# A batched convolution in fp16 halves: image differences taken before the normalisation instead of after it

**Profiler page.** How to read it: one execution, slowest core, us unless ns; L and a number is a source line. 1 busy time by engine, 2 the same in 40 slices (tenths; PEclk the granted TensorE clock), 3 DMA queues, 4 the chain that set the end, 5 groups by cost and what they waited for, 6 DMA issues and landing times.

```text
span 314.1 us, 9770 instructions
## 1 busy us (share of the span) xinstructions
PE 290.8 (93%) x3467; PEld 201.5 (64%) x3467; DVE 268.1 (85%) x358; ACT 224.3 (71%) x327; POOL 177.6 (57%) x338
## 2 busy tenths in 40 slices
PE   7957896995999999999999999999999999999990
PEld 4624575663766766666766677767777777776760
DVE  4699697989998999999999989898999999996221
ACT  3888686968696887879696969788787968570300
POOL 6338456493855657584929485665658493934000
PEclk9989999999999999999999999999999999999996
DMA  8868536679898998999898979999998958489505
GB/s 145 150 140 210 141 88 177 166 160 240 166 241 194 225 223 194 255 193 250 176 248 175 250 178 237 210 225 225 215 231 199 246 135 220 100 237 220 132 2 103
DMA packets 128255, 59.09 MB, mean 188 GB/s; under 512 B 122068, under 2 KB 122068, under 8 KB 128228
## 3 DMA queue, kind: packets, MB, share of 16 engines
q1 hardware_dynamic: 115204, 24.90, 42.1%
q0 software_dynamic: 9312, 33.04, 39.8%
q10 hardware_dynamic: 3712, 0.80, 1.4%
HBM read 12.88 MB, written 12.85 MB: 82 GB/s over the span
## 4 chain that ended last, share of the span: by engine, by line
PE 77%; DMA 6%; POOL 5%; DVE 5%; issue 3%; ACT 2%; DVEq 0%; POOLq 0%; ACTq 0%
PE ps_eo L858 23%; PE ps_x L858 19%; PE ps_s L858 18%; PE ps_y L858 13%; DMA xb<-xs 5%; POOL xn L748 2%; DVE xs L487 2%; POOL xb L718 1%; DMA wnat<-L_conv_weight 1%; DVE e L464 1%; PE ps_eo L822 1%; PE ps_x L822 1%; PE ps_stat L788 1%; DVE result L491 1%; ACT junk L322 1%
## 5 line engine op out<-in xcount | busy, mean ns | idle before, releaser
L718 POOL DMA_DIRECT2D xb<-xs x192 | 94.2, 497 | 56.2 <-DVE xs L487 52.8
L858 PE MATMUL ps_eo<-xs,w 128*64 128x392 f16 (+1 forms) x576 | 98.7, 324 | 0.0
L858 PE MATMUL ps_eo<-xb,w 128*64 128x392 f16 (+1 forms) x576 | 98.7, 324 | 0.0
L858 PE MATMUL ps_s<-xb,w 128*64 128x392 f16 (+1 forms) x384 | 68.1, 326 | 6.9 <-DMA xb<-xs 6.8
L858 PEld LDWEIGHTS ps_eo<-xb,w 128*64 128x64 f16 x576 | 61.7, 109 | 16.0
L858 PE MATMUL ps_s<-xs,w 128*64 128x392 f16 (+1 forms) x384 | 69.0, 326 | 2.4 <-ACT m L358 2.4
L858 PEld LDWEIGHTS ps_eo<-xs,w 128*64 128x64 f16 x576 | 61.7, 109 | 9.5
L858 PE MATMUL ps_x<-xb,w 128*64 128x392 f16 x384 | 67.7, 328 | 0.0
L858 PE MATMUL ps_x<-xs,w 128*64 128x392 f16 x384 | 67.7, 328 | 0.0
L352 ACT ACTIVATE xs<-e 128x900 f16<-128x900 f32 x48 | 59.1, 1232 | 11.8 <-DVE e L464 10.9
L487 DVE TENSOR_TENSOR xs<-e,xs 128x900 f16<-128x900 f32 x48 | 65.2, 1358 | 0.8 <-ACT xs L352 0.5
(11 more groups left out here) (99 smaller groups left out, 453.1 us busy)
## 6 DMA issues: line engine op xcount, KB each, us to landing
xb<-xs POOLq DMA_DIRECT2D x96, 168.8 KB, 4.3
xb<-xs POOLq DMA_DIRECT2D x96, 166.9 KB, 4.5
xraw<-x SPq DMA_DIRECT2D x124, 98.0 KB, 3.0
out<-result SPq DMA_DIRECT2D x124, 98.0 KB, 4.5
xraw<-x ACTq DMA_DIRECT2D x4, 98.0 KB, 4.3
out<-result ACTq DMA_DIRECT2D x4, 98.0 KB, 3.7
wnat<-L_conv_weight POOLq DMA_DIRECT2D x1, 36.0 KB, 3.7
pts<-L_conv_P POOLq DMA_DIRECT2D x2, 1.1 KB, 3.0
```

Source lines behind the costliest of these rows:

```text
L718: pool.dma_start(dst[32 * g:32 * g + 32, 0:run - line * past], src[32 * f:32 * f + 32, line * past:run]).then_inc(shifted[par][b], DMA)
L858: last = pe.matmul(into[p:p + HALF, :, 0:PER * wide], w[:, n // 2, s, q, t, :], moving.rearrange("p n q m -> p n (q m)"), start=fresh and ...
```

**Old kernel.**

- time, median of 3 runs: 319.48 us (314.32 to 322.06)
- time of the profiled execution: 315.94 us
- its span: 314.1 us
- busy: TensorE, VectorE, ScalarE, GpSimd: 93%, 85%, 71%, 57%
- granted clock, mean: 0.985

**Task.**

```python
# x: (32, 32, 56, 56); weight: (32, 32, 9); P: (2, 32, 9); bias: (32,)
def reference(x, weight, P, bias):
    return x + conv(gn(x), weight, P, bias)

def gn(v):                          # 32 groups of one channel
    m, s = v.mean((2, 3)), v.var((2, 3))
    return (v - m) / sqrt(s + 1e-5)

def conv(x, weight, P, bias):
    ph = clip(P[0], -3, 3) + 3;  pw = clip(P[1], -3, 3) + 3
    ih, iw = floor(ph), floor(pw);  rh, rw = ph - ih, pw - iw
    kern = zeros((O, C, 7, 7))
    for di, dj, frac in [(0, 0, (1-rh)*(1-rw)), (0, 1, (1-rh)*rw),
                         (1, 0, rh*(1-rw)), (1, 1, rh*rw)]:
        kern[:, c, ih + di, iw + dj] += weight * frac
    return conv2d(x, kern, padding=3) + bias
```

**Change tried.** No normalised image is written. The input lies with a pitch of 64 and a pad line and pad columns, which are zero for the sums and then hold the mean of the plane (`pads`, `pad_sides`, on GpSimd). Differences are taken of the raw image; only the plain stream needs the mean taken off (`centre`). The scale goes into the highs (as ScalarE's scale) and the lows (a `scalar_tensor_tensor`), per image, a third at a time; the seeds read the padded image in two parts. The differences give all nine streams as contiguous runs in `e`. The filter sums are made on the hat functions, so that the matmul gives all filters; highs and lows are read from PSUM. The filters of the second row of taps are copies of the first, moved by partitions with eight transfers. The stationary operand is a strided view of `w`. The order of the prologue is new.

```diff
-        scale = sb("scale", [128, PER], fp32)
-        offset = sb("offset", [128, PER], fp32)
-
-
-
-        xn = sb("xn", [128, 2, 2, XLINES, WPAD // 2], fp32)
-        d = sb("d", [128, 2, XLINES, WPAD // 2], fp32)
-        e = sb("e", [128, 3, 2, XLINES, QS], fp32)
+        scale = sb("scale", [128, 2, PER], fp32)
+
+
+
+        e = sb("e", [128, NS, STREAM], fp32)
+        d = sb("d", [128, 2, STREAM + 2], fp32)
...
-        w = sb("w", [128, 2, NS, 2, 2, HALF], fp16)
+        diag = sb("diag", [CP, CHUNKS, ROW_HATS, CH], fp32)
+        cols = sb("cols", [CP, CHUNKS, BLOCKS, CH], fp32)
+        w = [sb(name, [128, 2, 2, CH, 2, blocks], fp16) for name, (_, blocks) in zip(("wfirst", "wlast"), PORTIONS)]
...
+        def portion(s):
+            return 0 if 2 * s < PORTIONS[0][1] else 1
+
+        def stationary(s, q, t, half):
+            n = portion(s)
+            block = 2 * s + q - PORTIONS[n][0]
+            return w[n][:, t, :, :, half, block].rearrange("p r o -> p (r o)")
...
-
-        FILTER_OF = (1, 2, 2, 3, 4, 4, 3, 5, 5)
-
-        def flat(ap):
-            return ap.rearrange("p s a b c -> p s (a b c)")
+            return (ps_eo, ps_x)[n][:, :, 0:CH * PORTIONS[n][1]].rearrange("p t (b o) -> p t b o", o=CH)
+
+        def filter_halves(n, half):
+            return w[n][:, :, 1, :, half, :].rearrange("p t o b -> p t b o")
...
+            def copy_filters(n):
+
+                sp.wait_ge(wlo_ready, 2 * n + 2)
+                for k in range(GROUPS - 1):
+                    src, dst = WINDOW.index(k), WINDOW.index(k + 1)
+                    sp.dma_start(w[n][32 * dst:32 * dst + 32, :, 0].rearrange("p t o a b -> p t (o a b)"),
+                                 w[n][32 * src:32 * src + 32, :, 1].rearrange("p t o a b -> p t (o a b)")
+                                 ).then_inc(w_copied[n], DMA)
+                src, dst = WINDOW.index(GROUPS - 1), WINDOW.index(0)
+                sp.dma_start(w[n][32 * dst:32 * dst + 32, 1, 0].rearrange("p o a b -> p (o a b)"),
+                             w[n][32 * src:32 * src + 32, 0, 1].rearrange("p o a b -> p (o a b)")
+                             ).then_inc(w_copied[n], DMA)
...
-            def normalise(u, r, first=False):
-                act.wait_ge(newton, NEWTON * (u + 1))
+            def high(v, par, b, first=False):
+                act.wait_ge(newton, NEWTON * (v + 1))
+                if b == 0:
+                    act.wait_ge(centred, v + 1)
+                act.wait_ge(differenced, DIFFS * v + (1, 4, 5)[b])
                 if not first:
 
-                    act.wait_ge(differenced, DIFFS * (u - 1))
-                    act.wait_ge(hi_ready, NS * (u - 1))
-                    act.wait_ge(lo_ready, NS * (u - 1))
+                    act.wait_ge(conv_done, NS * (v - 2) + 3 * b + 3)
                 for m in range(PER):
-                    act.activation(xn[0:96, r % 2, :, SLOTS * m + 1:SLOTS * m + 1 + ROWS, 1:1 + SIDE // 2],
-                                   image(r, m)[0:96, :].rearrange("p (n w k) -> p k n w", n=ROWS, k=2),
-                                   ACT.Identity, bias=offset[0:96, m:m + 1],
-                                   scale=scale[0:96, m:m + 1]).then_inc(normalised, 1)
...
-                act.activation(halves(par, 0, s, count), stream(s, par, count), ACT.Copy).then_inc(hi_ready, count)
+                    act.activation(halves(par, 0, b, m), third(b, m), ACT.Copy,
+                                   scale=scale[:, par, m:m + 1]).then_inc(hi_ready, 1)
...
+                into = pair_of((ps_x, ps_y)[k]).rearrange("p (n q m) k -> p m n q k", m=PER, q=QW)
+                for a, b, line in ((0, 96, 1), (96, 128, 0)):
+                    act.activation(into[a:b], at(a, b, r, line, k, (IMAGE, PER), (PITCH, ROWS), (4, QW), (2, 2)),
+                                   ACT.Copy, scale=scales[a:b, 2:3]).then_inc(seeded, 1)
...
+
+            def filter_high(n):
+                act.wait_ge(scales_ready, 1)
+                act.wait_ge(kern_in_psum, 2 * n + 2)
+                act.activation(filter_halves(n, 0), filters(n), ACT.Copy, scale=scales[:, 0:1]
+                               ).then_inc(whi_ready, 1)
...
-            def less(o, x0, shift, x1):
-                dve.tensor_tensor(o, both(x0, shift), both(x1, 0), ALU.subtract).then_inc(differenced, 1)
-
-            def odd_differences(u, par):
-                dve.wait_ge(normalised, NORMS * (u + 1))
-                dve.wait_ge(last_group_normalised, NORMS * (u + 1))
-                less(e[:, 1], xn[:, par, 0, :, 0:2 * QS:2], 2, xn[:, par, 0, :, 1:2 * QS:2])
-
-            def differences(u, par):
-                half = 2 * QS + 1
-                dve.wait_ge(normalised, NORMS * (u + 1))
-                dve.wait_ge(last_group_normalised, NORMS * (u + 1))
-                if not isinstance(u, int) or u:
-                    dve.wait_ge(lo_ready, NS * u)
-                even = xn[:, par, 1, :, 0:half]
-                before = bass.AP(tensor=even.tensor, offset=even.offset - 1, ap=even.ap)
-                less(d[:, :, :, 0:half], before, 1, xn[:, par, 0, :, 0:half])
-
-            def second_differences(u, i):
-                dve.wait_ge(differenced, DIFFS * u + 2)
-                less(e[:, i], d[:, i // 2, :, 0:2 * QS:2], 2, d[:, i // 2, :, 1:2 * QS:2])
-
-            def low(u, par, s, count):
-                dve.wait_ge(hi_ready, NS * u + s + count)
-                dve.tensor_tensor(halves(par, 1, s, count), stream(s, par, count), halves(par, 0, s, count),
-                                  ALU.subtract).then_inc(lo_ready, count)
+            def less(o, x0, x1):
+                dve.tensor_tensor(o, x0, x1, ALU.subtract).then_inc(differenced, 1)
+
+            def columns(r, col, step):
+                return at(0, 128, r, 0, col, (step, 2), (PITCH, XLINES), (4, QS))
+
+            def lines(ap, step):
+                return view(ap, (step, 2), (QS, XLINES), (1, QS))
+
+            def plain_differences(v, r):
+                dve.wait_ge(cols_padded, PADS * (v + 1))
+                dve.wait_ge(line_padded, PADS * (v + 1))
+                if not isinstance(v, int) or v:
+                    dve.wait_ge(lo_ready, PER_UNIT * (v - 1) + PER)
+                less(lines(e[:, 1], STREAM), columns(r, -2, 4), columns(r, 0, 0))
+
+            def odd_differences(v, r):
+                if not isinstance(v, int) or v:
+                    dve.wait_ge(lo_ready, PER_UNIT * v)
+                less(lines(e[:, 3], 3 * STREAM), columns(r, -1, 2), columns(r, 0, 0))
+
+            def even_differences(v, r):
+                if not isinstance(v, int) or v:
+                    dve.wait_ge(differenced, DIFFS * v)
+                less(lines(d[:, 0], STREAM + 2), columns(r, -3, 2), columns(r, -2, 0))
+
+            def second_differences(v, b):
+                dve.wait_ge(differenced, DIFFS * v + 3)
+                if isinstance(v, int) and v == 0:
+                    dve.wait_ge(tail_zeroed, 1)
+                less(e[:, 3 * b + 1:3 * b + 3], view(d[:, b - 1], (1, 2), (1, STREAM)),
+                     view(e[:, 3 * b], (0, 2), (1, STREAM)))
+
+            def low(v, par, b):
+                for m in range(PER):
+                    dve.wait_ge(hi_ready, PER_UNIT * v + PER * b + m + 1)
+                    dve.scalar_tensor_tensor(halves(par, 1, b, m), third(b, m), scale[:, par, m:m + 1],
+                                             halves(par, 0, b, m), ALU.mult, ALU.subtract).then_inc(lo_ready, 1)
...
-            for k in range(CHUNKS):
-                if k == 2:
...
-                dve.tensor_tensor(diag[:, k], hat[:, k, 0:16].unsqueeze(2).broadcast_to([CP, 16, CH]),
-                                  own[:, :].unsqueeze(1).broadcast_to([CP, 16, CH]), ALU.mult
+
+            def chunk(k):
+                dve.tensor_tensor(diag[:, k], hat[:, k, 0:ROW_HATS].unsqueeze(2).broadcast_to([CP, ROW_HATS, CH]),
+                                  own[:, :].unsqueeze(1).broadcast_to([CP, ROW_HATS, CH]), ALU.mult
                                   ).then_inc(diag_ready, 1)
-                dve.tensor_tensor(cols[:, k], ps_s[0:CP, CH * k:CH * k + CH].unsqueeze(1).broadcast_to([CP, 8, CH]),
-                                  hat[:, k, 16:24].unsqueeze(2).broadcast_to([CP, 8, CH]), ALU.mult
-                                  ).then_inc(cols_ready, 1)
...
+                dve.tensor_tensor(cols[:, k],
+                                  ps_s[0:CP, CH * k:CH * k + CH].unsqueeze(1).broadcast_to([CP, BLOCKS, CH]),
+                                  hat[:, k, ROW_HATS:ROW_HATS + BLOCKS].unsqueeze(2).broadcast_to([CP, BLOCKS, CH]),
+                                  ALU.mult).then_inc(cols_ready, 1)
+
+            chunk(0)
+            chunk(1)
+            mean(0, 0)
+            dve.wait_ge(negmean_ready, 1)
+            dve.wait_ge(line_zeroed, 2 * RING)
+            pad_lines(dve, 0)
 
             dve.wait_ge(wmax_row, 1)
```

(182 more changed lines are left out.)

314 lines of the change are left out of this document (137 added, 177 removed).

**Forecast.** The prediction took TensorE to bound the kernel once it runs, its 271 us staying; 7 us saved at the start and 3 to 5 us in units 1 and 2, some 11 of 319.5 us, gave 308 us, range 299 to 323.

**Effect.** Run time went up by 26.5%.

| | before | after |
|---|---|---|
| median | 318.69 us (10 runs, 314.32 to 322.94) | 400.82 us (10 runs, 398.85 to 408.49) |
| ratio | | 1.2649, 95% interval 1.2573 to 1.2726 |
| span of the profiled execution | 314.1 us | 396.8 us |
| granted clock, mean | 0.985 | 0.917 |

A forecast was written before the change was run, and what follows sets the result against it.

The forecast's parts named there:

- the steady 271 us: TensorE's matmuls in the steady units: 16 x 16.9 us, said to stay if the weight loads stay hidden.
- VectorE even: VectorE's differences and lows: five differences 5.5 us in all, six lows an estimated 0.9 us each; no net change claimed.
- none of this sets the end: New work on VectorE, ScalarE and GpSimd, including GpSimd's centring and pads: claimed not to set the end; no size given.
- the new prologue saves 7 us: Start of the kernel: first convolution matmul claimed to move from 34.16 us to about 27 us.
- The sum: Start: from 15.3 us, scales 0.3, filter high 0.7, image high 2.0, low 1.9, DMA issues 2.0, landing 4.4; together 26.6.
- Units 1 and 2: Late starts of these units, 6.5 us together: 3 to 5 us expected back without GpSimd's normalise.
- The other side: Stationary operand's strided columns: load 109 to 190 ns, 24 ns on each of 1632 pairs, kernel 347 us; slower 0.21.

**Why the prediction was wrong.**

The prediction said 308 us from a shorter start, with steady units that stay at 16.9 us. Measured: 400.8 against 318.7 us. The main cause is a handover between three engines in every unit. The mean goes from VectorE to GpSimd, which writes it into the pad lines (the first of two operations takes 1.1 or 4.0 us), ScalarE's squares wait for these lines, ScalarE's highs of another unit stand behind the squares in its queue, and VectorE waits 4.3 us a unit for the highs. Of the 13 steady units that have a next one beside them, in the nine where the GpSimd operation took 4.0 us the unit took 23.5 us, in the four where it took 1.1 us 20.6 us. With the two pad-line writes moved to VectorE the kernel took 358.6 us, 42 us less, and these units 19.5 us. The second cause is that the differences of the raw image read columns 16 bytes apart, at 1.9 in place of 1.1 us, three times a unit: with 8 bytes it took 358.1 us, 43 us less, of which 2.2 or 2.3 us a unit are the reads and the rest fewer long units and an earlier start. With both it took 333.8 us.

- *TensorE bounds the kernel, and count and size of the matmuls stay, so the steady 271 us stay.* The first half held for the kernel before. The second is the step that failed, and with it the sentence that nothing of the new work sets the end: with VectorE at 32.4 of 34 us beside the bound, a unit of 16.9 us had 0.8 us of room on VectorE, and the change put 2.0 us more work on it (18.1 in place of 16.1 us) and a wait of 2.6 or 5.3 us. A unit takes 21.9 us on average, which makes 70 of the 82.7 us between the spans.
- *VectorE even: the differences are five operations of 900 elements at 1.1 us, 5.5 in all.* The size was off by 2.4 us a unit. Three of them measured about 1.9 us. The 1.10 us came from operations that read neighbouring columns or every second one; these read every fourth. The lows are six of 1.02 us, 6.1 us, where 5.4 was estimated. The old ones were added up as 5.6 us from their rows in the start; from 150 to 300 us the large ones took 1.41 and not 1.19 us, which makes 6.3. So the lows are even after all, and the differences are the term that was mis-sized.
 The Trainium skill, "Advanced Engine Details and Errata", section "SBUF Cachelines", says that SBUF has lines of 16 bytes and that an access pattern needs at least two hits on a line for full speed. This case agrees: fp32 columns 8 bytes apart put two on a line and took 1.12 us, 16 bytes apart put one on a line and took 1.91 us.
- *GpSimd swaps its normalise for a centring and pads; none of this sets the end.* Wrong, and put at nothing without a reason. GpSimd's busy share did not even rise (57% before, 54% after). What counts is who waits for the new operations: the pad lines stand between the mean and the squares, where the kernel before had nothing, since it took squares of the unpadded image.
 The first write took 4.0 us in nine units and 1.1 in four; on VectorE the same shape took 0.22. It ended 0.3 to 0.4 us behind the end of one of VectorE's operations with two inputs in SBUF: at 186.93 us in one unit, when the last of four such in a row had ended at 186.58 us and one that reads PSUM had begun. Why it gets through behind the first of them in some units was not found. The Trainium skill, "SBUF — State Buffer", section "Who interferes with whom", says that a VectorE instruction with two SBUF inputs contends with a GpSimd instruction that reads SBUF, and calls the lock on the ports that they share exclusive. These ends fit that; no run here isolates it.
- *The first convolution matmul begins at 34.16 us; the new prologue saves 7 us.* The row was misread. It is the fourth stream, the first of the second third, which shares the bank `ps_s` with stream 0; it shows in the chain because TensorE had waited for the transfer before it. The first convolution matmul of before starts at 24.95 us and that of after at 32.05 us. So the start lost 7 us. The sum expected the new start at 27 us. It missed two things. TensorE waited until 28.6 us for the lows of the last filters too, and then ran ten matmuls on zeros, for 3.4 us, ahead of the first one of the convolution; the sum followed the first filters alone. And the highs and lows of the first filters took 2.46 and 2.42 us; only 0.7 was set down, for the high. They write fp16 elements 32 bytes apart; with adjacent columns they took 0.67 and 0.9 us, and the first matmul started at 29.3 us. It also started at 29.6 us in the run with the pad lines on VectorE and 8-byte reads, whose filters were strided, so the earlier start is not shown to be due to the filters alone.
- *Units 1 and 2 start 3 to 5 us earlier without the normalise.* Units 0 and 1 are 27.9 us apart in place of 22.3, and units 1 and 2 23.5 in place of 16.5. The first distance is not the loop's: with the pad lines written by VectorE it is 28.6 us. Its cause stays open.
- *The other side: strided columns take a weight load to 190 ns and the kernel to 347 us.* The load did go to 199 ns, and the sum built on it was wrong: a matmul measures 329 ns beside 326, so the load is hidden. With adjacent columns alone the kernel took 390.2 us, 10.6 us less; on top of both other edits the ratio to the kernel before went from 1.048 to 1.039, about 3 us. The direction of this rival came true by other causes.

These rows stand at the start of the two kernels. On before's timeline, stream 0 (behind a warming matmul on zeros):

```profile
24.95 0.39 PE L858 MATMUL ps_s<-xs,w 128*64 128x392 f16 x1
```

what TensorE did in after just ahead of the same instruction (which starts at 32.05 us there, at the lower clock, and takes 0.60 us):

```profile
28.68 0.83 PE L898 MATMUL ps_x<-zeros 128*128 128x392 f16 x2 [4.13 <-DVE wlast L657]
29.30 2.82 PE L885 MATMUL ps_s<-zeros 128*128 128x392 f16 x8
```

What stays open: with both main causes and the strided loads taken away the kernel took 329.1 us against 316.7. Between the two spans, 12.6 us, 5.5 are 14 units at 17.31 in place of 16.92, in which VectorE still waits 1.3 us each for ScalarE; 7.4 us are the later write of `eo` in unit 1, that is the later start and the long first unit, which were not tried by themselves. Open is also what the lower clock of TensorE cost in the slow kernel: it was gone in the runs with the pad lines on VectorE, and not changed by itself.

**What to carry to other kernels.**

When the second engine has 0.8 us of room in 17, a small operation counts by who waits for it: for each new one, write down what it waits for, what waits for it, and what stands behind that waiter in its in-order queue. Take the price of a read from a row with the same distance between elements, not only the same count. When a kernel has several kinds of units, sort them before you average: what differs between the long and the short ones points at the cause. And before a row of the chain is called the first of something, look on the engine's timeline whether the same tile was written earlier.

**What the runs showed of the hardware.**

- VectorE on fp32: 900 elements take 1.12 us with 8 bytes between elements and 1.91 us with 16, all else alike.
- Writing fp16 elements 32 bytes apart is slow: ScalarE's 512 elements from PSUM took 2.46 us, and 0.67 us with adjacent ones; VectorE's 256 elements, with one input at the same distance, took 1.39 and 0.47 us.
- A load of 64 fp16 columns takes 199 ns with 32 or 36 bytes between columns and 109 ns with adjacent ones, and nearly all of it hides behind matmuls of 392 columns: 3 ns a matmul.
- A GpSimd operation of 112 elements took 4.0 us in nine units and 1.1 us in four, each time beginning about 0.2 us behind the same VectorE operations; it ended 0.3 to 0.4 us behind the end of one of them.
- It goes the other way too: with ScalarE's squares moved, 24 of VectorE's 96 lows took over 1.5 us in place of 1.0, each beside GpSimd's centring.
- In the first unit a GpSimd operation on two elements took 4.97 us, where the same one takes 0.2 us in the steady units; three of VectorE's differences ran beside it.
